# A decoder layer's batch pipeline: layer norms on ScalarE, context loads in parts, a small rope table, a new order

## The edit

Four things are changed together. The normalised row is made by ScalarE as scale times x plus bias, where GpSimd makes the bias (minus mean times inverse deviation) in one more small operation. The context, loaded before in two parts at the start, is loaded in four parts of two batches, each issued in one of the steps 1 to 4, and the router's constants after them. The rope table is stored for one head (100x64 values and not 100x1024) and read by all heads through a broadcast pattern; the rotated bias is made on VectorE and not on GpSimd. Last, the lags, the order of parts on each engine and the PSUM banks are assigned anew; the copies of the transposed softmax of the second attention move from ScalarE to VectorE. The number of steps stays at 15. Waits in `vacated` follow the new banks and are left out below, as are the changes of bank numbers.

```diff
-        rope_sb = sb("rope_sb", [S, 2, QKW])
+        rope_sb = sb("rope_sb", [S, 2, 2, DK])
...
-            nc.gpsimd.tensor_tensor(rstd[k][:], veps[k][:], mhalf[:], ALU.pow).then_inc(rstd_made[k], 1)
...
+            def deviation(k, b, done):
+                pool.wait_ge(mv_made[k], b + 1)
+                nc.gpsimd.tensor_add(veps[k][:], mv[k][:, 1:2], eps[:]).then_inc(veps_made[k], 1)
+                pool.wait_ge(veps_made[k], 2 * b + 1)
+                at_least(pool, done, b)
+                nc.gpsimd.tensor_tensor(rstd[k][:], veps[k][:], mhalf[:], ALU.pow).then_inc(veps_made[k], 1)
+                pool.wait_ge(veps_made[k], 2 * b + 2)
+                nc.gpsimd.tensor_scalar(nmr[k][:], mv[k][:, 0:1], rstd[k][:], -1.0, ALU.mult, ALU.mult
+                                        ).then_inc(rstd_made[k], 1)
...
+            def normalised(k, b, zb, done, reader):          # on ScalarE
+                act.wait_ge(rstd_made[k], b + 1)
+                at_least(act, reader, b)
+                nc.scalar.activation(zb[:], xs[:, b, :], ACT.Identity, bias=nmr[k][:], scale=rstd[k][:]).then_inc(done, 1)
...
-            def normalised(k, b, zb, done, reader):          # on VectorE
-                dve.wait_ge(rstd_made[k], b + 1)
-                at_least(dve, reader, b)
-                nc.vector.scalar_tensor_tensor(zb[:], xs[:, b, :], mv[k][:, 0:1], rstd[k][:].to_broadcast([S, D]),
-                                               ALU.subtract, ALU.mult).then_inc(done, 1)
...
-                nc.vector.tensor_tensor(t1[:], bank[6][0:S, 0:QKW], rope_sb[:, 0], ALU.mult)
+                nc.vector.tensor_tensor(by_heads(t1[:]), by_heads(bank[0][0:S, 0:QKW]), angles(0), ALU.mult)
...
-            sp.dma_start(xs[:, 0, :], x[0]).then_inc(ld["x0"], 16)
+            sp.dma_start(xs[:, 0:2, :], x[0:2].rearrange("b s d -> s b d")).then_inc(ld["x0"], 16)
+            sp.dma_start(rope_sb[:], rope).then_inc(ld["rope"], 16)
...
-            for n, some in enumerate((slice(0, 2), slice(2, B))):
-                sp.dma_start(ctxT[:, some], ctx_t[:, some]).then_inc(ld[f"ctxT{n}"], 16)
+            def context_loaded(n):
+                some = slice(2 * n, 2 * n + 2)
+                sp.dma_start(ctxT[:, some], ctx_t[:, some]).then_inc(ld[f"ctx{n}"], 16)
...
             def maxima_rows(b):
...
+                if b < B // 2:
+                    context_loaded(b)
+                elif b == B // 2:
+                    constants_loaded()
```

More of the change, by code:

```diff
@@ L90, in decoder_layer @@
         rstd = [sb(f"rstd{i}", [S, 1]) for i in range(3)]
+        nmr = [sb(f"nmr{i}", [S, 1]) for i in range(3)]
         eps = sb("eps", [S, 1])
@@ L342, in _, with constants_loaded @@
                                  ctx_n[some, 128 * c:128 * c + MC[c]].rearrange("b p d -> p b d")
[L343 to L347, removed]
+                                 ).then_inc(ld[f"ctx{n}"], 16)
+            def constants_loaded():
+                sp.dma_start(rc[:], router_const).then_inc(ld["rc"], 16)
+                sp.dma_start(tie[:], tie_order.partition_broadcast(S)).then_inc(ld["rc"], 16)
+                sp.dma_start(bef_sb[:], before).then_inc(ld["rc"], 16)
+                sp.dma_start(stp[:], steps.partition_broadcast(S)).then_inc(ld["rc"], 16)
             def maxima_rows(b):
@@ L368, in step @@
             def step(on):
[L369 to L372, removed]
+                turn(on, 0, next_w1)
+                turn(on, 0, next_w2)
+                turn(on, 6, rows_stored)
+                turn(on, 0, maxima_rows)
             attentions(step)
@@ L377, in stacks, with by_heads, angles @@
             return held.bitcast(fp16)[:, 0:H // 2 * S].rearrange("p (j s) -> p j s", j=H // 2)
+        def by_heads(ap):
+            return ap.rearrange("p (k h d) -> p k h d", k=2, h=H)
+        def angles(n):
+            return rope_sb[:, n].unsqueeze(2).to_broadcast([S, 2, H, DK])
         def swapped(ap):
@@ L430, in maxima_split, with deviation1, deviation2, deviation3 @@
                 nc.gpsimd.tensor_sub(nparts[:, 2], nrest[0][:], nparts[:, 1]).then_inc(np_ready, 1)
+            def deviation(k, b, done):
[7 more added lines that the diff above has]
+                                        ).then_inc(rstd_made[k], 1)
+            def deviation1(b):
+                deviation(0, b, z1_ready)
+            def deviation2(b):
+                deviation(1, b, z2_ready)
+            def deviation3(b):
+                deviation(2, b, z3_ready)
             def x_biased(b):
@@ L467, in pool_constants @@
                                         channel_multiplier=1).then_inc(masks_made, 1)
[L468 to L476, removed]
             def pool_fillers():
@@ L491, in step @@
             def step(on):
[L492 to L497, removed]
+                if on(0) == 0:
+                    pool_constants()
                 turn(on, 1, q_biased)
                 turn(on, 1, k_biased)
[L500 to L503, removed]
+                turn(on, 1, q_low)
+                turn(on, 7, deviation3)
                 turn(on, 1, k_low)
@@ L506, in step @@
                     pool_fillers()
-                turn(on, 1, q_low)
-                turn(on, 3, x_biased)
+                turn(on, 0, deviation1)
+                turn(on, 4, deviation2)
+                turn(on, 2, w1_low_a)
+                turn(on, 2, w1_low_b)
+                turn(on, 2, w2_low_a)
+                turn(on, 2, x_biased)
+                turn(on, 2, w2_low_b)
+                turn(on, 1, maxima_split)
             attentions(step)
@@ L541, in _, with norm1, norm2, norm3 @@
             nc.scalar.copy(idh[:], idf[0:S, 0:S]).then_inc(masks_cast, 1)
+            def normalised(k, b, zb, done, reader):
+                act.wait_ge(rstd_made[k], b + 1)
+                at_least(act, reader, b)
+                nc.scalar.activation(zb[:], xs[:, b, :], ACT.Identity, bias=nmr[k][:], scale=rstd[k][:]).then_inc(done, 1)
+            def norm1(b):
+                normalised(0, b, z1, z1_ready, z1T_made)
+            def norm2(b):
+                normalised(1, b, z2, z2_ready, z2T_made)
+            def norm3(b):
+                at_least(act, z3_stored, 16 * b)
+                normalised(2, b, z3, z3_ready, z3T_made)
             def z1T_copied(b):
@@ L652, in step @@
             def step(on):
[L653 to L662, removed]
+                turn(on, 1, qT_copied)
+                turn(on, 1, kT_copied)
+                turn(on, 0, norm1)
+                turn(on, 2, w2_high)
                 turn(on, 0, z1T_copied)
-                turn(on, 4, w2_high)
-                turn(on, 1, v_high)
+                turn(on, 4, norm2)
+                turn(on, 2, exp_a)
+                turn(on, 2, exp_high_a)
+                turn(on, 4, z2T_copied)
                 turn(on, 5, exp2)
-                turn(on, 1, kT_copied)
+                turn(on, 3, oT_copied)
+                turn(on, 2, exp_b)
+                turn(on, 2, exp_high_b)
                 turn(on, 7, z3T_copied)
-                turn(on, 4, z2T_copied)
-                turn(on, 1, qT_copied)
-                turn(on, 5, p2T_copied)
+                turn(on, 1, w1_high)
+                turn(on, 0, q_high)
+                turn(on, 1, maxima_copied)
+                turn(on, 4, g_copied)
+                turn(on, 0, k_high)
+                turn(on, 6, norm3)
+                turn(on, 0, v_high)
             attentions(step)
@@ L698, in _, with statistics @@
         def _(dve):
-            def statistics(k, b, done):
+            def statistics(k, b):
+                at_least(dve, mv_made[k], b)
                 dve.sem_inc(waited, 1)
@@ L726, in pads, with biases_turned @@
                 nc.vector.engine_nop().then_inc(pads_set, 1)
+            def biases_turned():
+                dve.wait_ge(ld["rope"], 16)
+                dve.wait_ge(ld["bias"], 16)
+                nc.vector.tensor_tensor(by_heads(rb[:]), by_heads(bias[:, 0:QKW]), angles(0), ALU.mult)
+                for j in range(2):
+                    last = nc.vector.tensor_tensor(by_heads(rb2)[:, :, :, j::2], by_heads(bias[:, 0:QKW])[:, :, :, 1 - j::2],
+                                                   angles(1)[:, :, :, j::2], ALU.mult)
+                last.then_inc(rb_step, 1)
+                dve.wait_ge(rb_step, 1)
+                nc.vector.tensor_tensor(rb[:], rb[:], rb2, ALU.add).then_inc(rb_step, 1)
             def stats1(b):
[L729 to L733, removed]
+                dve.wait_ge(ld["x0" if b < 2 else "x"], 16)
+                statistics(0, b)
             def v_low(b):
                 dve.wait_ge(vh_made, b + 1)
-                nc.vector.tensor_tensor(vl[:, b % 2, :, 0:DK], bank[7][0:S, 0:D].rearrange("p (h d) -> p h d", h=H),
+                nc.vector.tensor_tensor(vl[:, b % 2, :, 0:DK], bank[4][0:S, 0:D].rearrange("p (h d) -> p h d", h=H),
                                         vh[:, b % 2, :, 0:DK], ALU.subtract).then_inc(vl_made, 1)
```

(105 more changed lines are left out.)

198 lines of the change are left out of this document (71 added, 127 removed).

## The computation

```
def _layernorm(x, axis=-1, eps=1e-05):
    m = jnp.mean(x, axis=axis, keepdims=True)
    v = jnp.var(x, axis=axis, keepdims=True)
    return (x - m) / jnp.sqrt(v + eps)
...
x = x + attention(_layernorm(x))          # q, k, v; rope on q and k; softmax; Wo
x = x + cross_attention(_layernorm(x), ctx)  # softmax(ex @ eother^T) @ ctx
x = x + experts(_layernorm(x))            # each expert takes T // E = 100 tokens at most
```

## The kernel as it stood

| what | value |
|---|---|
| median time of 3 runs | 284.81 us (281.31 to 288.85) |
| time of the profiled execution | 283.62 us |
| its span | 281.9 us |
| PE (TensorE) busy | 203.8 us, 72% |
| DVE (VectorE) busy | 164.8 us, 58% |
| POOL (GpSimd) busy | 137.7 us, 49% |
| ACT (ScalarE) busy | 112.0 us, 40% |

### Profiler output for the unedited kernel

One profiled execution on the slowest core, in us unless ns is written; L12 is line 12 of the kernel. 1 busy time (PEld: TensorE's weight loads), 2 busy tenths in 40 slices (PEclk: granted clock), 3 DMA queues, 4 the chain that ended last, 5 costly groups with the idle time before them and its releaser, 6 DMA issues.

```text
span 281.9 us, 5501 instructions
## 1 busy us (share of the span) xinstructions
PE 203.8 (72%) x1828; PEld 138.9 (49%) x1828; DVE 164.8 (58%) x367; ACT 112.0 (40%) x223; POOL 137.7 (49%) x210
## 2 busy tenths in 40 slices
PE   1848759966999969989887959310222699999971
PEld 0324416433766646567565746110111487878850
DVE  1536426778479895786989663479666134444430
ACT  2034326654568727757654432300000244434420
POOL 4585528594578666777676241100013775222222
PEclk9967865895599977979998886855555599999998
DMA  6999830205004230323340311100001667000000
GB/s 195 262 344 369 238 96 4 77 3 151 0 4 149 55 98 4 107 74 88 96 122 15 92 30 29 44 0 0 0 1 40 201 180 148 30 32 20 2 0 0
DMA packets 12388, 23.93 MB, mean 85 GB/s; under 512 B 2794, under 2 KB 8249, under 8 KB 12234
## 3 DMA queue, kind: packets, MB, share of 16 engines
q1 hardware_dynamic: 9690, 18.28, 21.6%
q0 software_dynamic: 1792, 4.49, 6.2%
q10 hardware_dynamic: 880, 0.82, 1.0%
HBM read 21.05 MB, written 3.47 MB: 87 GB/s over the span
## 4 chain that ended last, share of the span: by engine, by line
PE 20%; DVE 11%; issue 11%; POOL 7%; DMA 1%; ACT 1%; POOLq 0%; DVEq 0%
PE pair L1356 10%; PE pair L1365 7%; DVE pT L914 3%; DVE top L912 3%; POOL rstd L301 2%; PE pair L1344 1%; DMA ctxN<-table,row_in 1%; POOL w2l L454 1%; POOL w2l L458 1%; POOL veps L298 1%; DVE nmax L762 1%; DVE ph L985 1%; PE pair L1294 1%; POOL xs L437 0%; POOL w1l L447 0%
## 5 line engine op out<-in xcount | busy, mean ns | idle before, releaser
L715 DVE SCALAR_TENSOR_TENSOR z<-xs,mv,rstd 100x256 f32<-100x256 f32 x24 | 32.8, 1365 | 9.4 <-POOL rstd L301 9.1
L1356 PE MATMUL pair<-ctxT,w1h 128*128 128x128 f16 x224 | 27.5, 229 | 2.1 <-issue 1.4
L533 POOL DMA_INDIRECT out_dram<-ctxN,row_out x12 | 12.2, 1018 | 25.9 <-DVE ctxN L1021 25.6
L1356 PE MATMUL pair<-ctxT,w1l 128*128 128x128 f16 x112 | 24.6, 225 | 0.0
L1043 PE MATMUL pair<-idf,z 100*128 100x100 f32 x48 | 9.8, 300 | 18.8 <-DVE z L715 18.7
L686 ACT CAST ctxT<-pair 128x256 f16<-128x256 f32 x14 | 5.2, 372 | 43.1 <-PE pair L1344 43.1
L1365 PE MATMUL pair<-w2h,ctxT 128*128 x112 | 20.7, 272 | 1.5 <-DVE ctxT L1025 1.3
L1021 DVE SCALAR_TENSOR_TENSOR ctxN<-pair,gate,ctxN 128x256 f32<-128x256 f32 x12 | 5.8, 484 | 26.3 <-PE pair L1365 26.3
L1057 PE MATMUL pair<-wqkv,z1T 128*100 128x512 f32 x32 | 20.1, 764 | 0.7 <-ACT z1T L547 0.7
L298 POOL TENSOR_TENSOR veps<-mv,eps 100x1 f32<-100x1 f32 x24 | 7.2, 302 | 26.9 <-DVE mv L709 26.9
L762 DVE TENSOR_REDUCE nmax<-pair 100x8 f32<-100x800 f32 x16 | 15.2, 983 | 7.4 <-PE pair L1090 7.4
(11 more groups left out here) (225 smaller groups left out, 604.9 us busy)
## 6 DMA issues: line engine op xcount, KB each, us to landing
w_in<-w_dram SPq DMA_DIRECT2D x16, 512.0 KB, 3.8
ctxT<-ctx_t_dram SPq DMA_DIRECT2D x1, 2166.0 KB, 17.1
ctxN<-ctx_n_dram SPq DMA_DIRECT2D x2, 768.0 KB, 18.6
table<-xs SPq DMA_DIRECT2D x8, 100.0 KB
table<-z ACTq DMA_DIRECT2D x8, 100.0 KB
wqkv<-wqkv_t_dram SPq DMA_DIRECT2D x2, 384.0 KB, 3.9
ctxT<-ctx_t_dram SPq DMA_DIRECT2D x1, 722.0 KB, 11.7
ctxN<-ctx_n_dram SPq DMA_DIRECT2D x1, 630.0 KB, 17.3
```

The source lines that it names most:

```text
L533: nc.gpsimd.indirect_dma_start(out_rows, bass.IndirectOffsetOnAxis(row_out[:, t:t + 1], 0), rows[t][:, 0:D], None, bounds_check=B * S - 1, ...
L715: nc.vector.scalar_tensor_tensor(zb[:], xs[:, b, :], mv[k][:, 0:1], rstd[k][:].to_broadcast([S, D]), ALU.subtract, ALU.mult).then_inc(done, 1)
L1356: last = mm(bank[1][:, f * SLOT:(f + 1) * SLOT], wp[:, expert[b], n, w], xp[1 - k][:, n], start=(n == 0 and wp is w1h and xp is xh), stop= ...
```

## On the chip

Change in run time: -4.5%.

The changed kernel takes 270.82 us (median of 4 runs, 268.81 to 271.16); the kernel before, over 4 runs, takes 285.77 us (281.31 to 288.85). The ratio is 0.9553, with a 95% interval of 0.9425 to 0.9681. That is 15 us less by the medians; the spans of the two profiled executions differ by 12.7 us (281.9 and 269.2), as the ratio does. The profiled execution of the changed kernel took 270.89 us.

A forecast was written before the change was run, and what follows sets the result against it. TensorE's unchanged work was taken as a floor near 145 us in the first 180 us, leaving its idle time to win. Gains of 8 and 7 us, less 2, make 13 us off 285: 272 us, range 260 to 285.

The forecast's parts named there:

- The normalisations on VectorE are the largest cost, and the long ones are collisions with GpSimd: Batch stage: normalisations cost VectorE 32.8 us, 1.365 us each, 0.48 alone; the long ones look like collisions with GpSimd.
- the piece named for it: First 180 us: largest named piece of TensorE's idle time, 18.7 us in which transposes wait for normalised rows.
- ScalarE does them in 0.5 us each, with room: Normalisations moved to ScalarE: estimated 0.5 us each, 12 us in all; ScalarE busy only 88.1 of 180 us.
- GpSimd's added operation: On the path to each normalised row: 24 small GpSimd operations, about 0.3 us each or 7 us.
- TensorE's work stays the same and sets a floor near 145 us for the batch stage; only its 35.5 us of idle time can be won: First 180 us: TensorE busy 144.5 us with unchanged work, a floor near 145; only 35.5 us idle can be won.
- 8 us from the first 60 us, since shorter lags fill the pipeline earlier and the context is out of the way: First 60 us: about 8 us of TensorE's 17.5 us idle time taken back by shorter lags and freer DMA queues.
- 7 us from the filled pipeline, less 2 us for the longer chain: Rest of the pipeline after 60 us: 7 us of idle time taken back, less 2 us for the chain through GpSimd.
- the total of 13 us: Whole kernel: 8 us from the first 60 us plus 7 us later, less 2 us, off 285 us.
- The context in four parts relieves the start: First 60 us: context no longer fills the DMA queues, whose share is 0.61; counted within the 8 us there.
- Routing and experts stay at 102 us: After the batch stage: the routing stage and the experts, 102 us, stay as they are.
- The strongest way to the other side: 15 steps: TensorE waits on ScalarE or GpSimd, adding 0.5 us per norm, ending near 292 us; slower given 0.12.

## Afterwards

### Why the time came out so

The main cause: on VectorE the normalisation, an instruction with two inputs in SBUF, was held up by GpSimd's weight splits, and what stood behind it in VectorE's queue came late. Moving it to ScalarE frees VectorE of that. Moved alone, in the kernel before, it gives 266.5 us against 284.8. With the norms and the loads changed but the old order kept, the kernel takes 261.8 us. An unread instruction of the normalisation's form, added to that kernel at the old places, brings it to 285.8 us; an unread row maximum, which takes as long as an undisturbed normalisation, brings 264.8 us at the same places. It is not the work on VectorE that cost, but 21 us beyond it (24 normalisations were busy for 32.8 us, where 24 times the undisturbed 0.48 us are 11.5).

TensorE felt it twice, as idle time and as a lower clock behind it. In the kernel before it stood idle for 4.1 us at 61.6 us, waiting for one normalisation held for 4.69 us, and from 65.7 to 77.7 us its granted clock was 0.50. Between the two kernels with unread instructions, the seven batches behind the first differ by 18.7 us: 6.2 us of idle time, and 12.5 us by which the same matmuls are longer at a granted clock of 0.87 in place of 1.00.

The changed kernel as a whole gains less than its best parts, 15 us by the medians, because its new order of parts costs 9 us at the start.

The Trainium skill, "SBUF — State Buffer", section "Who interferes with whom", says that VectorE and GpSimd share a pair of ports as an exclusive lock. It says that "a DVE instruction with two SBUF inputs contends with a GpSimd instruction that reads SBUF", and that on this chip a reduction never contends. The trace agrees on both: started beside the first of four splits, the two-input form took 4.70 us and the reduction 0.49 us. It also shows that the wait can last over several instructions of GpSimd: no gap stands between the four, and VectorE's instruction ended 0.3 us behind the fourth; beside two splits it took 2.48 us.

Now the steps of the prediction, which was 272 us (260 to 285) against 270.8 measured.

*The normalisations on VectorE are the largest cost, and the long ones are collisions with GpSimd.* Right, and shown by the unread instructions. But the piece named for it, 18.7 us in which the transposes wait for the normalised rows, is only a part: it fell to 12.9 us in the changed kernel, and in the faster one with the old order it is still 15.7 us. Only 5.0 of the 18.7 us lay among the seven batches behind the first, where the time was won. In that stretch TensorE also waited 3.7 us for VectorE's rope products and 2.3 us for its low parts of the exponentials, which the prediction did not name; in the changed kernel the first two of these three waits are gone and the third is 0.2 us. And the unread instruction of the same form, for which no transpose waits, costs the whole gain.

*ScalarE does them in 0.5 us each, with room.* 602 ns measured, 14.4 us in all; ScalarE went from 112.0 to 120.9 us busy. The room was there. GpSimd's added operation was put at 0.3 us; its median is 267 ns.

*TensorE's work stays the same and sets a floor near 145 us for the batch stage; only its 35.5 us of idle time can be won.* Wrong. TensorE's instructions are the same 1828, but in the batch stage its busy time fell from 144.9 to 138.2 us and its idle time from 35.7 to 29.7 us, so that shorter matmuls gave as much as shorter waits. With the old order kept the whole batch stage took 157 us with 129 us of TensorE busy. The granted clock from 60 to 120 us was 0.83 before, 0.94 after and 1.00 with the old order kept. Fewer gaps came with a higher clock, so a wait taken away brought more than its own length.

*8 us from the first 60 us, since shorter lags fill the pipeline earlier and the context is out of the way.* This is the step that failed. The first batch finished self-attention 7.8 us later, at 64.15 us in place of 56.36, and TensorE's idle time in the first 60 us rose from 17.5 to 19.65 us. With the same norms and loads but the old order and lags the first batch was there at 53.5 us and the kernel took 261.8 us: the new order costs 9 us, nearly all at the start. From 15 to 64 us VectorE waits 8.0 us there for the projections in place of 2.9 us, and 17.6 us in place of 2.8 us for the scores. Two more things are slower in the new order. GpSimd's bias additions take 1408 and 1475 ns (medians), before 722 and 724 ns; at 76.4 us one of 1.41 us runs beside VectorE's subtraction pT - ph, which also has two inputs in SBUF. The projections take 881 ns each in place of 721, at a granted clock of 0.66 in place of 0.85 from 15 to 60 us. How the 9 us divide among lags, order and banks was not tried.

*7 us from the filled pipeline, less 2 us for the longer chain.* Right in kind, too small: the interval from the first to the last residual addition fell by 18.2 us, from 103.7 to 85.5, and the drain by 2.3 us. That the total of 13 us came out near the 12.7 us of the profiled spans and the 15 us of the medians was luck: the start, forecast as a gain of 8, was a loss of 8, and the rest of the pipeline, forecast at 5, gave 20.5.

*The context in four parts relieves the start.* With the context loaded at the start again the changed kernel took 274.2 us, the first batch came 2.9 us later, and the wait of the scores for the small transfers of the maxima rose from 5.0 to 9.3 us. The term is a few us at most, and the intervals overlap. In the old order all the loads together, the context, the first two batches and the rope table, brought 4.7 us by the medians (266.5 to 261.8), with intervals that overlap too.

*Routing and experts stay at 102 us.* Right: 101.3 before, 101.4 after.

*The strongest way to the other side, 292 us from an order that makes TensorE wait for norms in the queues of ScalarE and GpSimd.* It did not come: TensorE's wait for the normalised rows fell. With the normalisations put back on VectorE in the new order the kernel took 289.6 us, but that is another mechanism, as the normalisations were then held up by the splits for longer than before (1725 ns each, before 1365). That the two times lie close is chance.

### What to carry to other kernels

Where a VectorE instruction's duration varies at a fixed shape (here 0.47 to 4.69 us), look at GpSimd's timeline beside it. If it has two SBUF inputs and GpSimd reads SBUF in a run of instructions, try moving it to ScalarE before touching the order. A stand-in whose result nobody reads, at the same place in the queue, tells a collision from mere occupancy. A named wait that shrinks less than the kernel gains is not the whole explanation. Look at TensorE's busy time and granted clock too. When several things change together, try each alone: here one part was worth 18 us, and the new order took 9 back.

### What was not expected of the hardware

The hold-up does not end with the GpSimd instruction that caused it: with four splits of 1.15 us back to back, VectorE's normalisation took 4.7 us. And a hold-up can move to another instruction: with the norms and loads changed and the old order kept, the rope sum (two SBUF inputs) was longer than in the changed kernel, and yet the kernel was faster. Its group over the first 165 us, then that of the changed kernel:

```profile
L786 DVE TENSOR_TENSOR t<-t 100x512 f32<-100x512 f32 x8 | 12.1, 1515 | 0.3
```

```profile
L780 DVE TENSOR_TENSOR t<-t 100x512 f32<-100x512 f32 x8 | 5.5, 692 | 0.3
```

It is 1515 ns against 692 ns each, 6.6 us more of VectorE, in a kernel that is 9 us faster. What this hold-up still costs there was not tried; GpSimd waits 19.6 us for the rope sums in that kernel and 22.8 us in the changed one.
